# Input x in four parts with own counts, tables later, and twelve top-k half-steps ahead of the attention loop

**Profile.** One profiled execution on the slowest core, in us unless ns is written; L12 is line 12 of the kernel. 1 busy time (PEld: TensorE's weight loads), 2 busy tenths in 40 slices (PEclk: granted clock), 3 DMA queues, 4 the chain that ended last, 5 costly groups with the idle time before them and its releaser, 6 DMA issues.

```text
span 1536.6 us, 20618 instructions
## 1 busy us (share of the span) xinstructions
PE 1369.4 (89%) x6966; PEld 1021.4 (66%) x6966; DVE 975.5 (63%) x2142; ACT 580.2 (38%) x1541; POOL 528.5 (34%) x530
## 2 busy tenths in 40 slices
PE   0788787888898999979999999999999999998798
PEld 0444454566676867757778777777777777776555
DVE  2699998386733488852232556777777777776633
ACT  1466654352321345432121233344343443434231
POOL 4001000543323324231120235454554554543163
PEclk9989985899998999989999999999999999999799
DMA  4111111311321000001120221111121111200001
GB/s 153 49 35 36 35 35 43 121 58 62 103 69 55 1 1 29 15 27 43 42 55 14 66 92 44 54 55 49 35 80 31 56 48 37 81 22 1 7 1 55
DMA packets 54218, 72.75 MB, mean 47 GB/s; under 512 B 6098, under 2 KB 24786, under 8 KB 54116
## 3 DMA queue, kind: packets, MB, share of 16 engines
q1 hardware_dynamic: 53152, 70.20, 14.7%
q10 hardware_dynamic: 964, 1.25, 0.2%
HBM read 56.75 MB, written 10.49 MB: 44 GB/s over the span
## 4 chain that ended last, share of the span: by engine, by line
PE 63%; DVE 21%; issue 6%; POOL 4%; ACT 3%; DMA 2%; SPq 0%; POOLq 0%; DVEq 0%; ACTq 0%
PE bank L412 16%; PE bank L416 14%; PE bank L417 14%; PE bank L2309 3%; DVE topv L1527 3%; PE bank L2287 2%; PE bank L2202 2%; DVE top L1521 2%; PE bank L2184 2%; DVE xn L1795 1%; PE bank L479 1%; PE bank L2296 1%; DVE bank L1817 1%; DVE stats L434 1%; DVE xn L1781 1%
## 5 line engine op out<-in xcount | busy, mean ns | idle before, releaser
L1002 POOL TENSOR_TENSOR ring_l<-stage,ring_h 128x512 fp32r<-128x512 f32 x133 | 178.1, 1356 | 233.6 <-ACT ring_h L1157 233.6
L412 PE MATMUL bank<-xTh_b,ring_h 128*128 128x512 f32 x464 | 191.1, 412 | 2.8 <-issue 1.5
L416 PE MATMUL bank<-xTl_b,ring_h 128*128 128x512 f32 x464 | 185.3, 399 | 0.0
L417 PE MATMUL bank<-xTh_b,ring_l 128*128 128x512 f32 x464 | 185.0, 399 | 0.0
L1108 POOL TENSOR_TENSOR q<-xn 128x512 f32<-128x512 f32 x64 | 82.2, 1285 | 220.9 <-DVE xn L1795 220.9
L412 PE MATMUL bank<-ring_h,o3h 128*128 128x512 f32 x256 | 125.5, 490 | 0.8 <-issue 0.8
L1438 ACT ACTIVATE probsT<-bank 128x512 f32<-128x512 f32 x64 | 38.2, 598 | 205.7 <-PE bank L2296 205.7
L1447 ACT ACTIVATE probs<-bank,nbias 128x128 f32<-128x128 f32 x256 | 90.5, 366 | 54.5 <-DVE nbias L1819 54.5
L412 PEld LDWEIGHTS bank<-xTh_b,ring_h 128*128 128x128 f32 x464 | 88.7, 191 | 23.1 <-issue 4.4
L417 PEld LDWEIGHTS bank<-xTh_b,ring_l 128*128 128x128 f32 x464 | 88.3, 190 | 21.6
L416 PEld LDWEIGHTS bank<-xTl_b,ring_h 128*128 128x128 f32 x464 | 88.8, 191 | 18.5
(11 more groups left out here) (323 smaller groups left out, 3319.2 us busy)
## 6 DMA issues: line engine op xcount, KB each, us to landing
stage<-in_units_dram SPq DMA_DIRECT2D x133, 256.0 KB, 3.1
ring_l<-k SPq DMA_DIRECT2D x64, 64.0 KB, 2.0
raw_k<-kvs SPq DMA_DIRECT2D x16, 256.0 KB, 2.0
raw_v<-kvs SPq DMA_DIRECT2D x16, 256.0 KB, 2.0
kraw<-raw_k SPq DMA_DIRECT2D x16, 256.0 KB, 3.4
v<-raw_v SPq DMA_DIRECT2D x16, 256.0 KB, 2.9
stage<-in_context_dram SPq DMA_DIRECT2D x8, 256.0 KB, 3.0
mask<-in_mask_row_dram SPq DMA_DIRECT2D x8, 256.0 KB, 3.1
```

Source lines behind the costliest of these rows:

```text
L412: ins = nc.tensor.matmul(out_ap, wh, mh, start=start, stop=False)
L416: nc.tensor.matmul(out_ap, wh, ml, start=False, stop=False)
L417: return nc.tensor.matmul(out_ap, wl, mh, start=False, stop=stop)
L1002: nc.gpsimd.tensor_tensor(ring_l[:, place_of(u), :], stage[:, u % STAGE, :], f32(ring_h[:, place_of(u), :]), ALU.subtract).then_inc(w_lo, 1)
```

**Timings so far.**

| | before |
|---|---|
| median of 3 runs | 1541.08 us (1540.3 to 1542.48) |
| profiled execution, its own time | 1538.6 us |
| its span in the profile | 1536.6 us |
| TensorE busy | 1369.4 us (89%) |
| VectorE busy | 975.5 us (63%) |
| ScalarE busy | 580.2 us (38%) |
| GpSimd busy | 528.5 us (34%) |
| mean granted TensorE clock | 0.949 |

**Computes.**

```python
x = x + _L0_xattn_ref(_layernorm(x), ctx, mask, ...)   # the change acts here
x = x + _L0_ffn_ref(_layernorm(x), ...)
x = x + _L1_xattn_ref(_layernorm(x), ctx, ...)         # uses top-k of ctx alone
... # L1 ffn, L2 attention and ffn, L3 attention and ffn

# _L0_xattn_ref: 32 patches (8 batches x 4) of 128 columns, 8 heads of 8 channels
q = jnp.einsum('ed,bdw->bew', Wq, qp) + bq[:, None]
k = jnp.einsum('ed,bdw->bew', Wk, qp) + bk[:, None]
val = jnp.einsum('ed,bdw->bew', Wv, vp) + bv[:, None]
scores = jnp.einsum('bhdi,bhdj->bhij', qh, kh) / jnp.sqrt(jnp.asarray(dh, qh.dtype))
attn = jax.nn.softmax(scores, axis=-1)
o = jnp.einsum('bhij,bhdj->bhdi', attn, vh).reshape(BN, DK, W)

# _L1_xattn_ref: the 76 largest of 128 channels at each of 8 x 512 places of the context
cm = jnp.moveaxis(channel_map, 1, 2)
_, topk_idx = jax.lax.top_k(cm, k)
```

**Modification.** x is loaded in four parts of two batches, two from each of two queues, each part with its own semaphore, and the statistics wait part by part. iota moves from the semaphore of con to that of the later tables. The two first context blocks are loaded ahead of `topv`, and iota, the convolution and router tables behind it. On GpSimd the memsets of the value tile come ahead of the layer norm, the first `low0` ahead of the negation, and the negation is done in two halves of 16 tiles, after the first and the second `low0`. On ScalarE and GpSimd the split of the router weights comes later. VectorE does four half-steps of the top-k before the low part of the first projection and eight behind it, ahead of the loop; the loop's own schedule of seven to a group is unchanged, so it runs out of them at step 57 of 64.

```diff
--- before.py
+++ after.py
@@ -377,7 +377,7 @@
 
 
         s_con = sem("s_con")
-        s_x = sem("s_x")
+        s_x = [sem(f"s_x{i}") for i in range(4)]
         s_w0 = sem("s_w0")
         s_rest = sem("s_rest")
         s_topv = sem("s_topv")
@@ -872,39 +872,39 @@
 
             nc.sync.dma_start(con[:, :], d["con"]).then_inc(s_con, 16)
             nc.sync.dma_start(ident[:, :], d["ident"]).then_inc(s_con, 16)
-            nc.sync.dma_start(X[:, 0:4, :], d["x"][0:4].rearrange("b p s -> p b s")).then_inc(s_x, 16)
+            for i in (0, 2):
+                nc.sync.dma_start(X[:, 2 * i:2 * i + 2, :], d["x"][2 * i:2 * i + 2].rearrange("b p s -> p b s")).then_inc(s_x[i], 16)
             nc.sync.dma_start(rep_f[:, :], d["rep"]).then_inc(s_rep, 16)
             nc.sync.dma_start(place_f[:, :, :], d["place"]).then_inc(s_rep, 16)
             nc.sync.dma_start(mask_f[:, :], d["mask_row"]).then_inc(s_rep, 16)
             nc.sync.dma_start(mcol[:, :], d["mask_col"]).then_inc(s_rep, 16)
+            def unit_step(u):
+
+                if u >= STAGE:
+                    sp.wait_ge(w_lo, u - STAGE + 1)
+                nc.sync.dma_start(stage[:, u % STAGE, :], d["units"][u]).then_inc(s_unit[u % STAGE], 16)
+
+            load = Stream(unit_step)
+
+            def context0(b):
+
+                if b >= 2:
+                    sp.wait_ge(a0_rp, at0(2 * (b - 2), "v"))
+                nc.sync.dma_start(ctx_n[:, b % 2, :], d["context"][b]).then_inc(s_ctx[b % 2], 16)
+
+            def blocks0(to, fro, g, signal):
+
+                for h in range(4):
+                    rows = slice(32 * h, 32 * h + 32)
+                    nc.sync.dma_start(f32(to[rows, g % 2, :, h, :]), f32(by_tile(fro[rows, :]))).then_inc(signal[g % 2], 16)
+
+            context0(0)
+            context0(1)
             nc.sync.dma_start(topv[:, :, 0:P], d["context_lc"].rearrange("n p c -> p n c")).then_inc(s_topv, 16)
-            nc.sync.dma_start(iota[:, :], d["iota"]).then_inc(s_con, 16)
+            nc.sync.dma_start(iota[:, :], d["iota"]).then_inc(s_rest, 16)
             nc.sync.dma_start(conv[:, :], d["conv"][0].partition_broadcast(P)).then_inc(s_rest, 16)
             nc.sync.dma_start(br[:, :], d["br"][0].partition_broadcast(P)).then_inc(s_rest, 16)
             nc.sync.dma_start(wr[:, :, :], d["wr"].rearrange("a p j -> p a j")).then_inc(s_rest, 16)
-
-            def unit_step(u):
-
-                if u >= STAGE:
-                    sp.wait_ge(w_lo, u - STAGE + 1)
-                nc.sync.dma_start(stage[:, u % STAGE, :], d["units"][u]).then_inc(s_unit[u % STAGE], 16)
-
-            load = Stream(unit_step)
-
-            def context0(b):
-
-                if b >= 2:
-                    sp.wait_ge(a0_rp, at0(2 * (b - 2), "v"))
-                nc.sync.dma_start(ctx_n[:, b % 2, :], d["context"][b]).then_inc(s_ctx[b % 2], 16)
-
-            def blocks0(to, fro, g, signal):
-
-                for h in range(4):
-                    rows = slice(32 * h, 32 * h + 32)
-                    nc.sync.dma_start(f32(to[rows, g % 2, :, h, :]), f32(by_tile(fro[rows, :]))).then_inc(signal[g % 2], 16)
-
-            context0(0)
-            context0(1)
             sp.wait_ge(su_zero, 1)
             for g in range(G0):
                 sp.wait_ge(a0_ev, at0(g, "k"))
@@ -1005,16 +1005,11 @@
             lo = Stream(lo_step)
             link(g, p_chain, nc.gpsimd.memset(mhalf[:, :], -0.5))
             nc.gpsimd.memset(k0b.bitcast(F32), 0.0).then_inc(su_zero, 1)
+            link(g, p_chain, nc.gpsimd.memset(v0[:, :, :, :, :], 0.0))
+            nc.gpsimd.memset(v0[:, :, :, :, 8:9], 1.0).then_inc(su_zero, 1)
             ln_pool(g, LN_L0A[0])
             g.wait_ge(su_w0, 1)
             nc.gpsimd.tensor_tensor(w0l[:, :], w0[:, :], f32(w0h[:, :]), ALU.subtract).then_inc(su_w0, 1)
-            link(g, p_chain, nc.gpsimd.memset(v0[:, :, :, :, :], 0.0))
-            nc.gpsimd.memset(v0[:, :, :, :, 8:9], 1.0).then_inc(su_zero, 1)
-            g.wait_ge(su_wr, 1)
-            nc.gpsimd.tensor_tensor(wrl[:, :, :], wr[:, :, :], f32(wrh[:, :, :]), ALU.subtract).then_inc(su_wr, 1)
-            g.wait_ge(s_topv, 16)
-            nc.gpsimd.tensor_scalar(topv[:, :, 0:P], topv[:, :, 0:P], -1.0, 0.0, ALU.mult, ALU.add).then_inc(a0_neg, 1)
-
             def low0(b):
 
                 g.wait_ge(a0_in, b + 1)
@@ -1024,6 +1019,13 @@
 
             for b in range(B):
                 low0(b)
+                if b < 2:
+                    g.wait_ge(s_topv, 16)
+                    some = topv[:, 16 * b:16 * b + 16, 0:P]
+                    nc.gpsimd.tensor_scalar(some, some, -1.0, 0.0, ALU.mult, ALU.add).then_inc(a0_neg, 1)
+                if b == 1:
+                    g.wait_ge(su_wr, 1)
+                    nc.gpsimd.tensor_tensor(wrl[:, :, :], wr[:, :, :], f32(wrh[:, :, :]), ALU.subtract).then_inc(su_wr, 1)
                 if b == 5:
                     lo.upto(2)
 
@@ -1034,7 +1036,7 @@
                 g.wait_ge(s_ctxT[k % 2], 16 * (k // 2 + 1))
                 nc.gpsimd.tensor_tensor(cTl[:, k, :], chunk(k), f32(cTh[:, k, :]), ALU.subtract).then_inc(c_lo, 1)
             lo.upto(5)
-            g.wait_ge(s_rest, 80)
+            g.wait_ge(s_rest, 96)
 
             def one_hot(q):
 
@@ -1157,22 +1159,21 @@
                 nc.scalar.activation(ring_h[:, place_of(u), :], stage[:, u % STAGE, :], ACT.Copy).then_inc(w_hi, 1)
 
             hi = Stream(hi_step)
-            nc.scalar.dma_start(X[:, 4:8, :], d["x"][4:8].rearrange("b p s -> p b s")).then_inc(s_x, 16)
+            for i in (1, 3):
+                nc.scalar.dma_start(X[:, 2 * i:2 * i + 2, :], d["x"][2 * i:2 * i + 2].rearrange("b p s -> p b s")).then_inc(s_x[i], 16)
             nc.scalar.dma_start(w0[:, :], d["w0"]).then_inc(s_w0, 16)
             nc.scalar.dma_start(bias_f[:, :], d["b0"]).then_inc(s_w0, 16)
             nc.scalar.dma_start(bo[:, :], d["bo"]).then_inc(s_w0, 16)
             nc.scalar.dma_start(w0v[:, :], d["w0"][:, W0V:W0O]).then_inc(s_w0, 16)
 
             a.wait_ge(s_w0, 64)
-            a.wait_ge(s_con, 48)
+            a.wait_ge(s_con, 32)
             nc.scalar.activation(w0h[:, :], w0[:, :], ACT.Copy).then_inc(su_w0, 1)
             nc.scalar.activation(bias_a[:, :].bitcast(F32R), bias_f[:, :], ACT.Identity,
                                  scale=con[0:2, C_RA:C_RA + 1]).then_inc(su_bias, 1)
             a.wait_ge(s_rep, 64)
             nc.scalar.activation(rep[:, :, :].rearrange("p a b -> p (a b)"), rep_f[:, 0:8 * P], ACT.Copy).then_inc(su_rep, 1)
             nc.scalar.activation(place[:, :, :], place_f[:, :, :], ACT.Copy).then_inc(su_rep, 1)
-            a.wait_ge(s_rest, 48)
-            nc.scalar.activation(wrh[:, :, :], wr[:, :, :], ACT.Copy).then_inc(su_wr, 1)
 
             def inputs0(b):
 
@@ -1223,6 +1224,8 @@
             queries0(0)
             keys0(0)
             values0(0)
+            a.wait_ge(s_rest, 64)
+            nc.scalar.activation(wrh[:, :, :], wr[:, :, :], ACT.Copy).then_inc(su_wr, 1)
             a.wait_ge(su_mk, 3)
 
             def exponentials0(n):
@@ -1489,9 +1492,11 @@
 
             nc.vector.memset(ones_r[:, :].bitcast(F32), 1.0)
             nc.vector.memset(ones0[:, :], 1.0)
-            v.wait_ge(s_con, 48)
-            v.wait_ge(s_x, 32)
+            v.wait_ge(s_con, 32)
+            nc.vector.memset(topv[:, :, P:P + 4], DUMMY)
             for b in range(B + 2):
+                if b % 2 and b < B:
+                    v.wait_ge(s_x[b // 2], 16)
                 ln_step(v, LN_L0A[0], b)
             for b in range(4):
                 ln_norm(v, LN_L0A[0], b, xn[:, b, :]).then_inc(a0_x, 1)
@@ -1507,14 +1512,13 @@
             v.wait_ge(su_any, 1)
             nc.vector.scalar_tensor_tensor(bcol[:, :], bank[2][:, 0:32], 0.0, ncol[:, :], ALU.is_gt, ALU.mult).then_inc(su_mk, 1)
 
-            v.wait_ge(a0_neg, 1)
-            link(v, v_chain, nc.vector.memset(topv[:, :, P:P + 4], DUMMY))
-
             def tiles_of(k):
 
                 return range(k // ROUNDS * 4, k // ROUNDS * 4 + 4)
 
             def find(k):
+                if k in (0, 4 * ROUNDS):
+                    v.wait_ge(a0_neg, 1 + k // (4 * ROUNDS))
                 if k:
                     v.wait_ge(a0_tk, k)
                 for i in tiles_of(k):
@@ -1572,7 +1576,9 @@
                 nc.vector.tensor_tensor(to, bank[4 + g % 2][:].rearrange("i (p h c) -> i p h c", p=4, h=4)[:, :, :, 0:8], by,
                                         ALU.mult).then_inc(a0_po, 1)
 
+            top(4)
             low_qk0(0)
+            top(8)
             for l in range(4 * G0 + 4):
                 g, p = l // 4, l % 4
                 if l < 4 * G0:
@@ -1612,7 +1618,7 @@
             ln_step(v, LN_L0F[0], B)
             ln_step(v, LN_L0F[0], B + 1)
 
-            v.wait_ge(s_rest, 48)
+            v.wait_ge(s_rest, 64)
             ln_dve(v, *LN_L0F, xTh_a, xTl_a)
             router_dve(v, 0, LN_L1X[0])
...
```

(16 more changed lines are left out.)

**Predicted.** The prediction took the wait for iota to hold the start and VectorE to limit the loop (44.60 us busy of 48). 1541.1 - 14 (start) - 6 (loop) gave about 1521 us, range 1512 to 1530.

**Effect.** The kernel now needs 1.3% less time.

The changed kernel takes 1522.03 us (median of 4 runs, 1520.05 to 1523.26) against 1541.73 us for the kernel before (4 runs, 1540.3 to 1542.48). The ratio is 0.9872 with a 95% interval of 0.9855 to 0.9889: it is 19.7 us, 1.3%, faster.

The account below looks back on a forecast made before the run.

Parts of the forecast that it names:

- The start gains about 14 us: Kernel start: with iota off the path, the loop starts at about 37 us instead of 51.53, a gain of about 14 us.
- the gate: Kernel start: the landing of topv, taken as 20.9 us plus about 1.5 us for two context blocks, holds the start.
- The eight half-steps behind the low part fit in VectorE's wait: Before the loop: eight top-k half-steps lie in the gap where VectorE waited 8.56 us and fit almost exactly.
- The four half-steps ahead of the low part are on the path, 4 us: Kernel start: four half-steps (4 us) follow half the negation (1.8 us), so the low part starts at about 28 us.
- The twelve half-steps give back 6 of their 12 us in the loop: Loop's last seven steps: about 12 us of VectorE work leaves; 20.6 us becomes 14 us, a gain of about 6 us.
- What follows only shifts: Behind the loop: a chain that should only shift, with no gain or loss of its own.
- The way to the other side: Topv 10 us later, loop at about 49 us, TensorE-bound last steps, 5 us later clock loss: 1544 us; slower 0.02.

**Why the prediction was right, point by point.**

The main cause of the measured 19.7 us is that the first work on VectorE and ScalarE no longer waits for iota. This table of row numbers was loaded behind the context for the top-k, its issue alone took 10.3 us there, and it counted on the semaphore of two small constants that VectorE needs at once. With iota put back on that semaphore alone, and all else of the change kept, VectorE waited 19.86 us for it again, the attention loop started at 49.1 us instead of 36.25, and the kernel took 1534.6 us instead of 1522.0. That is 12.9 of the 15.3 us by which the loop starts earlier. It includes what the loading of x in parts gives, at most 2.4 us by an estimate from the traces, which no run separates. The other causes are GpSimd's new order, 5.9 us by the trace, and the shorter end of the loop, 4.3 us, less some 3 us for the half-steps that now lie ahead of the first projection's low part.

- **The start gains about 14 us: right in size, it was 15.3, but the gate was another.** The step said that with iota gone the gate is the context for the top-k, landing at 22.4 us, and that statistics and projection are done by then. The context landed at 20.45 us, and GpSimd negated it only at 20.92 us, because its own chain from the first statistics (8.50 us) through the first low part ended there. With iota put back this chain shifted whole: the context had landed at 20.6 us and waited until 33.83 us for GpSimd. The two gates lay 0.5 us apart, so taking the wrong one cost little, and that is luck. What follows was as predicted: 1.9 us of negation, 4.1 us of half-steps, 9.3 us to the first minimum. The landing was taken 2 us too late; the context landed at 20.0 us before, and with 512 KB of context blocks ahead of it only 0.5 us later, not 1.5.
- **The eight half-steps behind the low part fit in VectorE's wait: right.** With eight or twelve half-steps ahead VectorE waits 0.3 us for the first scores, without any 8.6 us, and the eight alone leave the start of the loop at 32.9 us.
- **The four half-steps ahead of the low part are on the path, 4 us: right, with a real price of 3.3 us in the traces.** Without them the low part waits for the first projection instead. The prediction did not weigh this price against what they save: without any of the twelve the changed kernel took 1522.2 us against 1522.0. By the traces the twelve save 4.3 us at the loop's end and cost 3.3 at its start. In the kernel before, where the low part came late anyway, the same twelve cost nothing at the start and the time fell by 6.0 us (3.9 to 8.2).
- **The twelve half-steps give back 6 of their 12 us in the loop: the mechanism was right, the size too large.** From step 57, counted from 0, to the marking of the crucial channels right behind the loop it was 25.5 us and is 21.2 us, so they gave 4.3 us. The prediction took 2.9 us a step before and 2.0 us after (and 7 x 2.9 is 20.3, not 20.6). The six intervals from step 57 to step 63 measured 2.9 us each before and 2.3 after, or 1.8 without the wait named next. The term that was missing is a wait in the last group. ScalarE evicts the keys, then it is 4.0 us from the first issue of the four key-block transfers to the last landing. This was hidden under the top-k and now holds TensorE 2.5 us and VectorE 3.1 us; with these transfers left out the same stretch was 2.7 us shorter. In a whole loop without top-k, where most steps also project for later groups, a step took 2.5 us, with TensorE busy 86% of a middle stretch.
- **What follows only shifts: right.** From that marking to the end of the kernel it is 1293 us in both profiles.
- **The way to the other side**, a context that lands 10 us later and clock lost in later stages, did not happen.

The sum, 14 + 6 = 20 us, is nearer to the measured 19.7 than its terms deserve: the start was taken 1.3 us too small and the loop's end 1.7 us too large, and the two errors nearly cancel. What stays open is the timed gain of the half-steps in the kernel before: the times say 6.0 us, with 3.9 at the lower end, where the traces show 4.3.

**What to carry to other kernels.**

List what each first instruction waits for, and count on its semaphore only what it reads; a late table on an early counter can cost the difference of the two landings, and here cost all of it, 12.9 us. When a landing and an engine's own chain end close together, as here at 20.45 and 20.92 us, read the wait in front of the instruction to see which one holds it. Work moved out of a loop is worth the distance to the next limit, not its own length: 91 us of VectorE work taken from this loop gave 25 us, in one run. Filler work belongs behind the instruction that starts the long chain, where the engine waits, and not in front of it: here 4.1 us of it in front moved the loop by 3.3 us, and eight half-steps behind moved it by nothing.

**What the runs showed of the hardware that was not expected.**

The loop's length varies with the granted TensorE clock, although VectorE is its limit on average. With twelve half-steps ahead it took 188.4 us from the first minimum to the mark of its end at a mean granted clock of 0.92, 189.6 us at 0.91 in the kernel before with the half-steps alone, and 196.0 us at 0.86 in the changed kernel with iota back on the first semaphore, by the same instructions. Two stretches of that last execution, in the columns of the earlier trace rows, show where:

```profile
72.00:93.00 21.00, 20.77 (x96) 11.92 (x97) 17.40 (x77) 11.07 (x25) 1.27 (x1) 0.53 0.09 26
49.00:72.00 23.00, 18.45 (x101) 11.19 (x100) 22.48 (x99) 12.87 (x30) 0.00 (x0) 0.98 0.24 70
```

From 72 to 93 us the granted clock was 0.53, near the lower of its two levels, 1.2 GHz, after a stretch at 0.98 in which TensorE was busy 18.45 us of 23. At the lower level TensorE is busy 20.77 us of 21 and VectorE only 17.40: the limit changes hands. What brought the clock down there no run shows. A spread of up to 7.6 us in the length of the loop is larger than what the half-steps are worth, so the whole loop of one execution can't price them. The short stretch behind step 57 can: it took 21.15, 21.2 and 21.3 us in the same three executions.
